# Two bias products moved out of the expert tiles of a two-layer attention and mixture-of-experts kernel

**Trace summary.** How to read it: one execution, slowest core, us unless ns; L and a number is a source line. 1 busy time by engine, 2 the same in 40 slices (tenths; PEclk the granted TensorE clock), 3 DMA queues, 4 the chain that set the end, 5 groups by cost and what they waited for, 6 DMA issues and landing times.

```text
span 727.9 us, 14618 instructions
## 1 busy us (share of the span) xinstructions
PE 565.6 (78%) x4066; PEld 456.4 (63%) x4067; DVE 409.9 (56%) x1610; ACT 293.4 (40%) x936; POOL 197.7 (27%) x210
## 2 busy tenths in 40 slices
PE   1589888968975299999468889877978817999990
PEld 1367767857754177787446678766766615787870
DVE  6665666454557355555465755766455563555555
ACT  1266444323320155555226564545344203555540
POOL 1600012062124323333323200044044261333340
PEclk9899776566565599999869986979576557999995
DMA  7208999941021111111222200010000011111115
GB/s 213 58 1 92 118 133 125 127 80 26 16 39 45 42 42 49 47 50 48 75 78 76 72 1 1 1 44 20 26 15 16 15 44 37 44 52 46 49 36 173
DMA packets 72052, 41.38 MB, mean 57 GB/s; under 512 B 21927, under 2 KB 67676, under 8 KB 71876
## 3 DMA queue, kind: packets, MB, share of 16 engines
q1 hardware_dynamic: 67460, 32.24, 24.4%
q0 software_dynamic: 4544, 8.54, 3.4%
HBM read 21.61 MB, written 19.96 MB: 57 GB/s over the span
## 4 chain that ended last, share of the span: by engine, by line
PE 56%; DVE 16%; DMA 8%; issue 7%; SPq 6%; ACT 3%; another core or an unknown queue 2%; POOL 1%; DVEq 0%; POOLq 0%; ACTq 0%
PE bank L495 7%; PE bank L433 6%; PE bank L671 6%; PE bank L457 4%; SPq L305 4%; PE bank L477 4%; PE bank L435 4%; PE bank L434 4%; PE bank L660 4%; DMA outputs_by_head<-o 3%; PE bank L653 2%; PE bank L673 2%; DVE xn L972 2%; PE bank L467 2%; PE bank L451 2%
## 5 line engine op out<-in xcount | busy, mean ns | idle before, releaser
L729 ACT ACTIVATE probs<-bank,negmax 128x128 f32<-128x128 f32 (+1 forms) x256 | 96.9, 384 | 160.8 <-DVE negmax L1079 154.4
L1079 DVE TENSOR_REDUCE negmax<-bank 128x2 f32<-128x256 f32 (+1 forms) x128 | 59.3, 463 | 103.6 <-PE bank L457 100.1
L412 POOL DMA_INDIRECT expert_results<-ysb,dest_i x78 | 76.7, 983 | 149.7 <-DVE ysb L1194 148.4
L401 POOL DMA_INDIRECT routed_rows<-xn,slots x64 | 62.0, 969 | 200.2 <-DVE slots L1022 184.8
L1030 DVE TENSOR_TENSOR hTl<-bank,hTh 128x512 fp32r<-128x512 f32 x78 | 54.0, 692 | 91.3 <-ACT hTh L781 89.2
L477 PE MATMUL bank<-cst,probs 128*88 128x128 f32 (+1 forms) x384 | 79.9, 327 | 12.6 <-ACT pT L738 7.0
L671 PE MATMUL bank<-w,hTh 128*128 x312 | 82.0, 341 | 0.6 <-DVE hTl L1030 0.3
L495 PE MATMUL bank<-pT,v 88*32 88x128 f32 (+1 forms) x768 | 69.2, 328 | 13.8 <-ACT pT L738 13.6
L774 ACT ACTIVATE work<-bank 128x512 f32<-128x512 f32 x78 | 46.6, 598 | 61.6 <-PE bank L653 54.4
L673 PE MATMUL bank<-w,hTl 128*128 x312 | 69.0, 221 | 0.0
L477 PEld LDWEIGHTS bank<-cst,probs 128*88 128x88 f32 (+1 forms) x384 | 51.1, 153 | 24.5 <-issue 18.1
(11 more groups left out here) (174 smaller groups left out, 1315.2 us busy)
## 6 DMA issues: line engine op xcount, KB each, us to landing
routed_rows<-blank SPq DMA_DIRECT2D x3, 2773.5 KB, 27.0
e_raw<-L_ffn_W SPq DMA_DIRECT2D x32, 256.0 KB, 3.2
xin<-routed_rows SPq DMA_DIRECT2D x78, 64.5 KB
e_raw<-expert_results SPq DMA_DIRECT2D x8, 256.0 KB, 3.6
work<-expert_results SPq DMA_DIRECT2D x8, 256.0 KB, 5.2
expert_results<-ysb,dest_i POOLq DMA_INDIRECT x78, 2.5
cst<-consts SPq DMA_DIRECT2D x1, 1094.5 KB, 5.2
x_tokens<-x SPq DMA_DIRECT2D x4, 256.0 KB, 5.3
```

Source lines behind the costliest of these rows:

```text
L401: nc.gpsimd.indirect_dma_start(xs_dram, bass.IndirectOffsetOnAxis(slots[:, 2 * n + b, k:k + 1], 0), xn2[:, n % 4, b, k, :], None).then_inc ...
L412: nc.gpsimd.indirect_dma_start(y_dram, bass.IndirectOffsetOnAxis(dest_i[:, p:p + 1], 0), ysb[:, p, :], None, bounds_check=last_result, oob ...
L729: last = nc.scalar.activation(probs[:, U % 2, hg, 0:kw], bank[U % 3][:, hg * kw:(hg + 1) * kw], ACT.Exp, bias=negmax[:, U % 4, hg:hg + 1], ...
L1079: nc.vector.tensor_reduce(negmax[:, U % 4, :], bank[U % 3][:, 0:2 * kw].rearrange("p (g k) -> p g k", g=2), AX.X, ALU.max, negate=True).th ...
```

**Timings so far.**

| what | value |
|---|---|
| median of three runs | 729.74 us (722.75 to 735.75) |
| the profiled execution, its own time | 729.74 us |
| its span | 727.9 us |
| TensorE matmul busy | 565.6 us (78%) |
| TensorE weight load busy | 456.4 us (63%) |
| VectorE busy | 409.9 us (56%) |
| ScalarE busy | 293.4 us (40%) |
| GpSimd busy | 197.7 us (27%) |
| chain of waits: TensorE, VectorE, DMA | 56%, 16%, 8% |

**Task.**

```python
def _L0_ffn_ref(x, Wr, W1, b1, W2, b2):     # layer 1: the same with relu
    ...
    for e in range(E):
        hdn = jax.nn.gelu(flat @ W1[e] + b1[e], approximate=False)
        y = hdn @ W2[e] + b2[e]
        out = out + gates[:, e:e + 1] * y
...
x = x + _L0_conv_ref(_ln_c(x), ...)
t = _to_tokens(x)
t = t + _L0_ffn_ref(_ln_t(t), ...)
...
x = x + _L1_conv_ref(_ln_c(x), ...)
t = t + _L1_ffn_ref(_ln_t(t), ...)
```

**Patch.** The first bias is now a row of the weights. As a row of the layer norm adds up to zero, the row's last value is minus the sum of the others: from every other row of `W1[e]` the last row is subtracted (on GpSimd, with a broadcast copy of that row in `e_row`), the last row is replaced by `b1[e]`, and the last row of the turned tile is held at one. The second bias is added to `x` for all tokens at once: `by_gate` holds each token's gate for each expert, it is turned, and four products with `b2` laid out in blocks, behind the last tile, give the term, which VectorE adds to `x` ahead of the combination. The bias parts on VectorE and `pick` go.

```diff
+        e_row = sb("e_row", [P, 2, HID])
+        b2_blocks = [sb(f"b2_blocks{l}", [P, 4 * P]) for l in range(2)]
+        by_gate = sb("by_gate", [P, 2, TILES, EXP])
+        gates_t = sb("gates_t", [P, P])
...
         def _(sp):
-                for r in (0, 32, 64):
-                    sp.dma_start(eb_raw[l][r:r + EXP, 0:HID], ins[f"L{l}_ffn_b1"]).then_inc(eb_ld[l], 16)
-                    sp.dma_start(eb_raw[l][r:r + EXP, HID:HID + P], ins[f"L{l}_ffn_b2"]).then_inc(eb_ld[l], 16)
+                for t in range(TILES):
+                    sp.dma_start(b2_blocks[l][EXP * t:EXP * (t + 1), t % 4 * P:(t % 4 + 1) * P], ins[f"L{l}_ffn_b2"])\
+                      .then_inc(eb_ld[l], 16)
...
-                sp.dma_start(e_raw[:, n % 2, 0:HID], ins[f"L{l}_ffn_W1"][e]).then_inc(e_ld[n % 2], 16)
+                last_row = ins[f"L{l}_ffn_W1"][e, P - 1:P, :]
+                sp.dma_start(e_raw[0:P - 1, n % 2, 0:HID], ins[f"L{l}_ffn_W1"][e, 0:P - 1, :]).then_inc(e_ld[n % 2], 16)
+                sp.dma_start(e_raw[P - 1:P, n % 2, 0:HID], ins[f"L{l}_ffn_b1"][e:e + 1, :]).then_inc(e_ld[n % 2], 16)
+                sp.dma_start(e_row[0:P - 1, n % 2, :], last_row.to_broadcast([P - 1, HID])).then_inc(e_ld[n % 2], 16)
...
         def _(pool):
-                for hi, _, src in jobs:
+                nc.gpsimd.tensor_tensor(raw[:, 0:HID], raw[:, 0:HID], e_row[:, n % 2, :], ALU.subtract).then_inc(e_diff, 1)
+                for hi, _, src in reversed(jobs):
+                    if src is jobs[0][2]:
+                        pool.wait_ge(e_diff, n + 1)
                     nc.gpsimd.tensor_copy(hi, src).then_inc(e_hi, 1)
...
         def _(pe):
                     three(dst, (xTh[:, p, :], xTl[:, p, :]),
-                          [w1[:, bass.ds(e, 1), part, :] for part in range(2)], stop=False)
-                    nc.tensor.matmul(dst, pick[:, bass.ds(e, 1), :], eb[l][:, 0:HID], start=False, stop=True).then_inc(s["g1"], 1)
+                          [w1[:, bass.ds(e, 1), part, :] for part in range(2)]).then_inc(s["g1"], 1)
...
-                    nc.tensor.matmul(dst, pick[:, bass.ds(e, 1), :], eb[l][:, HID:HID + P], start=False, stop=True, skip_group_check=True).then_inc(s["g2"], 1)
+                    last.then_inc(s["g2"], 1)
...
                     turn_h(i, i % 2)
+                    if i == NT - 1:
+                        pe.wait_ge(once["by_gate"], 2 * l + 2)
+                        nc.tensor.transpose(bank[0][:, 0:P], by_gate[:, 0].rearrange("p t e -> p (t e)"), ident)\
+                          .then_inc(once["gates_t"], 1)
                     second_product(i - 1, (i - 1) % 2, e[i - NT + 2])
                 second_product(NT - 1, (NT - 1) % 2, e[2])
+                pe.wait_ge(once["gates_c"], l + 1)
+                pe.wait_ge(eb_ld[l], 16 * TILES)
+                for g in range(4):
+                    rows = slice(32 * g, 32 * g + 32)
+                    nc.tensor.matmul(bank[BIAS_BANK[g]][:, :], gates_t[rows, :], b2_blocks[l][rows, :], start=True, stop=True)\
+                      .then_inc(s["gbias"], 1)
...
         def _(act):
-                    nc.scalar.copy(xTh[:, p, :], bank[p][:, 0:P]).then_inc(s["xth"], 1)
+                    nc.scalar.copy(xTh[0:P - 1, p, :], bank[p][0:P - 1, 0:P]).then_inc(s["xth"], 1)
...
+                act.wait_ge(once["gates_t"], l + 1)
+                nc.scalar.copy(gates_t[:], bank[0][:, 0:P]).then_inc(once["gates_c"], 1)
...
         def _(dve):
-            nc.vector.memset(blank[:, P:ROW], float(NOWHERE)).then_inc(blank_set, 1)
+            nc.vector.memset(blank[:, P:ROW], float(NOWHERE))
+            for l in range(2):
+                nc.vector.memset(b2_blocks[l][:], 0.0)
+            nc.vector.memset(e_row[:], 0.0).then_inc(blank_set, 1)
+            nc.vector.memset(xTh[:].bitcast(F32), 1.0)
+            nc.vector.memset(xTl[:].bitcast(F32), 0.0)
...
-            def biases(l, stage):
...
+                    dve.wait_ge(s["xbias"], 4)
...
-                            if 0 <= t - 3 < 4:
-                                biases(l, t - 3)
...
+                for k in range(2):
+                    last = nc.vector.tensor_tensor(by_gate[:, k].rearrange("p (n b) e -> p n b e", b=2),
+                                                   hots[:].rearrange("p n (b k) e -> p n b k e", k=2)[:, :, :, k, :],
+                                                   gate[:, k, :].rearrange("p (n b) -> p n b", b=2).unsqueeze(3)
+                                                   .to_broadcast([P, IMAGES, 2, EXP]), ALU.mult)
...
+                nc.vector.tensor_tensor(by_gate[:, 0], by_gate[:, 0], by_gate[:, 1], ALU.add).then_inc(once["by_gate"], 1)
...
+                for g in range(4):
+                    dve.wait_ge(s["gbias"], g + 1)
+                    xx = flat(x[:, 4 * g:4 * g + 4, :])
+                    nc.vector.tensor_tensor(xx, xx, bank[BIAS_BANK[g]][:, :], ALU.add).then_inc(s["xbias"], 1)
```

More of the change, by code:

```diff
@@ L39 @@
 TILES_IN_BODY = 4
+BIAS_BANK = (1, 2, 3, 5)
 PEEL = 1 + (NT - 3) % TILES_IN_BODY + TILES_IN_BODY
@@ L146, in program @@
         w2 = sb("w2", [P, EXP, CH, 2, P], F32R)
-        eb_raw = [sb(f"eb_raw{l}", [96, HID + P]) for l in range(2)]
-        eb_part = sb("eb_part", [96, HID + P], BF16)
-        eb = [sb(f"eb{l}", [96, HID + P], BF16) for l in range(2)]
+        e_row = sb("e_row", [P, 2, HID])
+        b2_blocks = [sb(f"b2_blocks{l}", [P, 4 * P]) for l in range(2)]
+        by_gate = sb("by_gate", [P, 2, TILES, EXP])
+        gates_t = sb("gates_t", [P, P])
         stats = sb("stats", [P, 4, 6])
@@ L184, in program @@
         topf = sb("topf", [P, 4])
-        hot = sb("hot", [P, 4, EXP])
+        hots = sb("hots", [P, IMAGES, 4, EXP])
         member = sb("member", [P, 2, EXP], BF16)
@@ L213, in program @@
         xTl = sb("xTl", [P, 2, P], F32R)
-        pick = sb("pick", [96, EXP, P], BF16)
         work = sb("work", [P, 4, HID])
@@ L239, in program @@
         wTc = sem("weights_copied")
+        e_diff = sem("expert_first_weights_less_last_row")
         e_hi = sem("expert_weights_hi")
@@ L245, in program @@
         o_ld = sem("outputs_regrouped")
-        once = {k: sem(k) for k in "cnt tchain tab gdiff gexp gate ebias".split()}
+        once = {k: sem(k) for k in "cnt tchain tab gdiff gexp gate by_gate gates_t gates_c".split()}
         out_done = sem("out_stored")
@@ L251, in program @@
             "norm ocopy oback ot oth otl proj resid t2 x2t logit rchain pos lg route rank slot "
-            "xt xth xtl g1 act ht hth htl g2 yev comb").split()} for l in range(2)]
+            "xt xth xtl g1 act ht hth htl g2 yev gbias xbias comb").split()} for l in range(2)]
         sc = [sem(f"rows_scattered{p}") for p in range(4)]
@@ L376, in split_expert @@
                     pool.wait_ge(S[0]["g2"], NT)
-                pool.wait_ge(e_ld[n % 2], 32 * (n // 2 + 1))
+                pool.wait_ge(e_ld[n % 2], 64 * (n // 2 + 1))
                 raw = e_raw[:, n % 2, :]
@@ L672, in second_product @@
                                          skip_group_check=True)
-                        nc.tensor.matmul(dst, hTl[:, p, at], w2[:, bass.ds(e, 1), c, 0, :], start=False, stop=False,
-                                         skip_group_check=True)
-                    nc.tensor.matmul(dst, pick[:, bass.ds(e, 1), :], eb[l][:, HID:HID + P], start=False, stop=True, skip_group_check=True).then_inc(s["g2"], 1)
+                        last = nc.tensor.matmul(dst, hTl[:, p, at], w2[:, bass.ds(e, 1), c, 0, :], start=False, stop=(c == CH - 1),
+                                                skip_group_check=True)
+                    last.then_inc(s["g2"], 1)
                 pe.wait_ge(e_split, EXP * (l + 1))
-                pe.wait_ge(once["ebias"], 4 * l + 4)
                 turn_x(0, 0, 0)
@@ L810, in _ @@
             for l in range(2):
-                nc.vector.memset(eb[l][:], 0.0)
                 last = nc.vector.memset(base[l][:, 0, 0, :], 0.0)
@@ L999, in route @@
                     elif k == 3:
-                        ins = nc.vector.tensor_tensor(hot[:], C("iota8").rearrange("p (a e) -> p a e", e=EXP),
+                        ins = nc.vector.tensor_tensor(hots[:, n], C("iota8").rearrange("p (a e) -> p a e", e=EXP),
                                                       topf[:].unsqueeze(2).to_broadcast([P, 4, EXP]), ALU.is_equal)
                     elif k == 4:
-                        hv = hot[:].rearrange("p (b k) e -> p b k e", k=2)
+                        hv = hots[:, n].rearrange("p (b k) e -> p b k e", k=2)
                         ins = nc.vector.tensor_tensor(member[:], hv[:, :, 0, :], hv[:, :, 1, :], ALU.add)
@@ L1016, in route @@
                         ins = nc.vector.tensor_tensor(hotpos[:].rearrange("p (b k) e -> p b k e", k=2),
-                                                      hot[:].rearrange("p (b k) e -> p b k e", k=2),
+                                                      hots[:, n].rearrange("p (b k) e -> p b k e", k=2),
```

(7 more changed lines are left out.)

**Estimate beforehand.** TensorE was taken to pace the expert stages. From 729.7 us, 23.4 went for the bias products; 2 for load waits, 2 behind the last tiles and 1 for clearings came back: 711 us, range 702 to 724.

**Outcome.** The edit cost 12.8% of the run time.

The changed kernel takes 840.22 us in the median of twelve runs (818.43 to 845.49), the kernel before 729.67 us (721.48 to 735.75). The ratio is 1.128, with a 95% interval of 1.118 to 1.139: slower. The profiled execution has a span of 841.2 us, 113.3 us more than the 727.9 us before.

A forecast was written before the change was run, and what follows sets the result against it.

The forecast's parts named there:

- run under attention: Attention stages: GpSimd's subtraction per expert and the added transfers are hidden there and were given no time of their own.
- The rival: Queue regrouping attention outputs: doubled transfers and longer splitting delay 16 image steps some 2.5 us each, +40 us; slower 0.06.
- The 23.4 us of the products: Expert tiles: dropping both bias products saves 0.30 us in each of 78 tiles, TensorE staying the pacer.
- the prediction's allowance of 2 us: Expert tiles: 2 us for more waits on row loads, which must fit two periods, 4.24 instead of 4.84 us.
- The part behind the last tile: End of each layer: four products and four additions stick out perhaps 1 us per layer, 2 us together.

**Why the prediction was wrong.**

The forecast was 711 us, within 702 to 724, by a gain in the expert tiles; measured were 840 us, outside it and on the other side.

**The main cause, and the step that failed.** The prediction said that GpSimd's subtraction and the added transfers of each expert "run under attention", and gave them nothing. It counted the transfers by their number and had no term for how long one takes. What decided was their row count. To keep the last row for the bias, the change loads 127 rows of the first weights where 128 were loaded, and adds a broadcast of the last row to 127 rows. These transfers ran at 23 to 26 GB/s, 10.2 us for 254 KB, while others ran at up to 341 GB/s; SyncE's queue stalled behind them by about 22 us per expert and more, and as the same queue stores and regroups the attention outputs of the first layer, the first of those left 42.5 us late and the first tile began at 353.5 us instead of 249.2. With each of the two loads cut into 112 and 15 rows, the kernel took 720.8 us against 725.0 before; with only the weights' load cut, 752.2 us in a single run; and the kernel before with nothing of the change but its loads took 834.3 us in a single run.

The mechanism is one of the Trainium skill, "DMA: Bandwidth & Descriptors", section "Why a DMA increments its semaphore by 16 and not by 1": a transfer is spread over the largest number of engines up to 16 that divides the slowest dimension on both sides, and 127 rows go to a single engine. This case agrees: while only such transfers ran (23 to 33 us of the changed kernel), the mean busy share of the sixteen engines was 0.07 at 25 GB/s, close to one of sixteen (0.06), and the loss is gone with 112 and 15 rows. The traces do not number the engines, so that it was exactly one is read from this share.

**The rival was the right one, with a wrong price.** The prediction named delay on that queue as the strongest way to end slower, at 2.5 us per image step and 750 us in all, and thought it unlikely. Its reason was that an image step has about 25 us; two slow loads per expert stall the queue for about 22 us by themselves. It came true, at 104.3 us in the first attention, and not as an equal delay of every step: the stores of the first five images left 42.5, 67.1, 84.8, 103.9 and 116.8 us later than before, and once the eighth expert was loaded the delay stayed at 102 to 104 us.

In the second attention, where no outputs go through that queue, 23.2 us were lost in the profiled runs. The stretches of that stage, first the kernel before, then the kernel after:

```profile
356.50:602.00 245.50, 182.76 (x1469) 148.22 (x1469) 147.52 (x575) 102.34 (x354) 61.37 (x65) 0.75 0.12 36
...
454.00:722.00 268.00, 206.33 (x1469) 166.75 (x1469) 149.47 (x570) 102.71 (x354) 71.44 (x73) 0.66 0.12 40
```

The same 1469 products took 23.6 us more of TensorE's time, at a granted clock of 0.66 instead of 0.75, a mean between the levels of 1.2 and 2.4 GHz; that is as much as the stage grew. In the kernel before with only the loads they took 14.1 us more and the stage 13.6 (259.6 against 246.0). So this part goes with the clock and not with a wait for the queue; why the clock fell there is not settled. In the first attention the two slow loads are the only difference between the changed kernel and the one with its loads cut, which reaches the first tile at 246.7 us.

**The 23.4 us of the products were too large by nearly half.** 78 tiles times 0.30 us assumed that TensorE's products pace every tile. With the two products simply left out, the kernel before gained 12.8 us (8.7 to 16.8). A tile in the middle of the loop did fall from 2.42 to 2.13 us. But at each turn of the loop, where TensorE's queue branches and reads the next expert numbers, the tile pair took 5.30 us beside 4.26 of two plain ones, where it had been 5.54 beside 4.84; so a round of four gave back 0.82 and not 1.20 us, which over 16 rounds is 6.1 of the 10.6 us that were missing. That the queue's own work, hidden before behind the longer tiles, now comes out is argued from the "issue" pieces of the chain at the turn in the first layer (0.10 to 0.13 us before, 0.23 to 0.41 without the products), not shown by an experiment. Where the rest went was not counted out; the seven tiles of each layer outside the loop, where the pipeline fills and drains, are a suspect. With the loads cut, loads of rows held the chain for 3.36 instead of 2.72 us in the first layer and for 2.92 and 1.13 instead of 3.17 in the second, 1.5 us in all, near the prediction's allowance of 2 us.

**The part behind the last tile was over-priced.** 2 us were allowed for the four bias products and additions of each layer. They cost nothing that the trace shows. The timeline of the kernel after, at the end of the first layer's tiles:

```profile
451.08 1.14 PE L718 MATMUL bank<-b_blocks,gates_t 32*128 32x512 f32 x8
...
453.04 2.47 DVE L1226 TENSOR_TENSOR x_tokens<-x_tokens,bank 128x512 f32<-128x512 f32 x4
453.89 0.98 POOL L421 DMA_INDIRECT expert_results<-ysb,dest_i  x1 [1.71 <-DVE ysb L1190]
458.89 1.26 DVE L883 SCALAR_TENSOR_TENSOR x_tokens<-e_raw,gate,x_tokens 128x128 f32<-128x128 f32 x4 [3.38 <-DMA e_raw<-expert_results]
```

(The four products have eight records in the trace.) The additions end at 455.5 us, and VectorE then idles 3.38 us for the results from DRAM. From the last store to the end it is 17.1 us, against 16.9 before.

**What remains of the gain.** With the loads mended the kernel is 0.9% faster (0.4 to 1.4%), 6.5 us by the ratio, where the products alone were worth 12.8. In its trace the tiles gained 5.4 and 5.1 us, but the second attention was 5.0 us longer than before, with TensorE's busy time unchanged (182.1 against 182.8 us), so this is not the clock. The subtraction is a suspect for that (without it the ratio is 0.983 instead of 0.991), but the intervals touch, and in single traces the second attention took 246 to 254 us in kernels without slow loads. This stays open.

**What to carry to other kernels.**

Before a load is cut by a row, look at what its row count becomes: 127 rows ran at about 25 GB/s, while 112 and 15 rows of the same data cost nothing that could be seen. A slow transfer also stalls whatever is issued behind it, so ask which critical stores share the queue. When issues take long, read the busy share of the DMA engines beside them: behind the clearing of `routed_rows` they were nine tenths busy, which is a matter of how much is moved, and behind the 127-row loads under a tenth, which was a matter of the load's shape. And a saving per tile holds for the tiles that the engine paces: price a loop's turn and the filling of the pipeline apart.

**What the runs showed of the hardware.**

- A transfer's slowness shows up as issue time of other instructions: the 2 KB bias row took 8.68 us to issue in the changed kernel and 0.25 us with the loads cut, and the second weights 10.16 instead of 0.40 us. The instruction that the profile charges isn't the one to blame.
- One slow load per expert cost about 31 us over the kernel without any (752.2 in one run against 720.8), two cost about 98 to 125 (818 to 845).
- VectorE's combining instruction, with two inputs from SBUF, took 0.35 us alone and up to 1.42 us beside GpSimd's 1.28 us instructions. The Trainium skill, "SBUF — State Buffer", section "Who interferes with whom", says that a VectorE instruction with two SBUF inputs contends with a GpSimd instruction that reads SBUF, and that contention for the ports which the two share is an exclusive lock; the step from 0.35 to 1.42 us, 1.07 us and so a little under one GpSimd instruction, agrees.
